# Second batch of a two-batch attention block: normalized and transposed one tile per head, staged in DRAM and loaded back, where it was done in one run of steps ahead of its first projection

**Trace summary.** One profiled execution on the slowest core, in us unless ns is written; L12 is line 12 of the kernel. 1 busy time (PEld: TensorE's weight loads), 2 busy tenths in 40 slices (PEclk: granted clock), 3 DMA queues, 4 the chain that ended last, 5 costly groups with the idle time before them and its releaser, 6 DMA issues. The chain is left out here.

```text
span 1193.8 us, 15854 instructions
## 1 busy us (share of the span) xinstructions
PE 1116.9 (94%) x5551; PEld 890.3 (75%) x5551; DVE 938.6 (79%) x1250; ACT 646.9 (54%) x833; POOL 832.1 (70%) x839
## 2 busy tenths in 40 slices
PE   4989999999999998889999999999999988779996
PEld 4878888888888887788888888888887777344443
DVE  7778888885888997758888888688887777877773
ACT  3476566664666666545666666556676655311110
POOL 3697888785878885587888888667976555135552
PEclk9999999999999998999999999999999999889998
DMA  5020000001000000000200000100000207758871
GB/s 194 19 90 26 27 18 19 18 27 37 18 18 27 19 19 18 18 27 19 96 28 18 26 19 27 27 19 18 27 19 18 80 9 296 316 205 307 305 275 38
DMA packets 31150, 84.63 MB, mean 71 GB/s; under 512 B 6871, under 2 KB 7383, under 8 KB 26848
## 3 DMA queue, kind: packets, MB, share of 16 engines
q1 hardware_dynamic: 22416, 66.23, 16.5%
q0 software_dynamic: 7168, 12.60, 3.1%
q10 hardware_dynamic: 1488, 4.78, 1.0%
HBM read 79.40 MB, written 16.78 MB: 81 GB/s over the span
## 5 line engine op out<-in xcount | busy, mean ns | idle before, releaser
L1355 POOL TENSOR_TENSOR psums<-psums,probs 128x512 f32<-128x512 f32 (+3 forms) x256 | 265.7, 1038 | 74.7 <-ACT probs L761 60.3
L758 ACT ACTIVATE probs<-probs 128x1024 f32<-128x1024 f32 (+1 forms) x160 | 155.9, 975 | 177.8 <-DVE probs L990 177.3
L996 DVE TENSOR_TENSOR p_lo<-probs,p_hi 128x1024 fp32r<-128x1024 f32 (+1 forms) x160 | 194.9, 1218 | 19.7 <-ACT p_hi L771 19.0
L1037 DVE SCALAR_TENSOR_TENSOR acc<-work,rinv,acc 128x512 f32<-128x512 f32 x248 | 179.6, 744 | 31.7 <-PE work L489 31.1
L771 ACT ACTIVATE p_hi<-probs 128x1024 fp32r<-128x1024 f32 (+1 forms) x160 | 155.0, 969 | 68.3 <-POOL probs L1345 48.0
L761 ACT ACTIVATE probs<-probs 128x1024 f32<-128x1024 f32 (+1 forms) x160 | 156.2, 976 | 5.2
L487 PE MATMUL ctx_ps<-p_hi,v_hi 128*128 128x512 f32 (+3 forms) x384 | 131.4, 342 | 7.6 <-DVE p_lo L996 7.3
L487 PE MATMUL work<-xt_hi,w_hi 128*128 128x512 f32 x320 | 129.7, 405 | 6.3 <-DVE xt_lo L1018 4.2
L487 PE MATMUL score_ps<-q_hi,k_hi 128*128 128x512 f32 (+3 forms) x384 | 133.4, 348 | 0.3 <-POOL k_lo L1333 0.3
L488 PE MATMUL score_ps<-q_lo,k_hi 128*128 128x512 f32 (+3 forms) x384 | 133.3, 347 | 0.0
L489 PE MATMUL score_ps<-q_hi,k_lo 128*128 128x512 f32 (+3 forms) x384 | 133.2, 347 | 0.0
(11 more groups left out here) (148 smaller groups left out, 2383.6 us busy)
## 6 DMA issues: line engine op xcount, KB each, us to landing
mask<-masks_dram SPq DMA_DIRECT2D x32, 1024.0 KB, 8.5
w_in<-w_dram SPq DMA_DIRECT2D x45, 256.0 KB, 2.7
wo_in<-wo_dram SPq DMA_DIRECT2D x32, 256.0 KB, 2.7
rows_scratch<-acc SPq DMA_DIRECT2D x2, 2048.0 KB, 8.4
rows_scratch<-late_rows ACTq DMA_DIRECT2D x2, 2048.0 KB, 15.7
acc<-x_dram SPq DMA_DIRECT2D x1, 2048.0 KB, 8.4
acc<-x_dram SPq DMA_DIRECT2D x6, 256.0 KB, 6.0
weight_t<-weight_dram SPq DMA_DIRECT2D x1, 1024.0 KB, 5.2
```

The costliest lines, as they stand in the source:

```text
L758: f(probs[:, s, 0:w_], probs[:, s, 0:w_], ACT.Tanh, scale=1.0 / (TANH_CAP * DH ** 0.5)).then_inc(tanhed, 1)
L996: v.tensor_tensor(p_lo[:, s, 0:w_], probs[:, c % P_SLOTS, 0:w_], p_hi[:, s, 0:w_].bitcast(F32), ALU.subtract).then_inc(p_split_lo, 1)
L1037: v.scalar_tensor_tensor(out=to, in0=work[:, i % 2, :], scalar=rinv[:, t:t + 1], in1=tile, op0=ALU.mult, op1=ALU.add).then_inc(bank_read, 1)
L1355: p.tensor_tensor(sums, sums, a, ALU.add).then_inc(p_added, 1)
```

**Starting point.**

| what | value |
|---|---|
| median of three runs (range) | 1194.02 us (1192.52 to 1198.68) |
| profiled execution: its own time, its span | 1195.59 us, 1193.8 us |
| granted TensorE clock, mean over the span | 0.981 |
| TensorE matmul busy | 1116.9 us, 94% |
| VectorE, ScalarE, GpSimd busy | 938.6, 646.9, 832.1 us |
| DMA moved | 84.63 MB, mean 71 GB/s |

**Reference program.**

```python
def _layernorm(x, axis=-1, eps=1e-05):
    m = jnp.mean(x, axis=axis, keepdims=True)
    v = jnp.var(x, axis=axis, keepdims=True)
    return (x - m) / jnp.sqrt(v + eps)

def _L0_attn_ref(hidden_states, Wq, Wk, Wv, Wo, bo):      # B, T, D = 2, 1024, 512; H, G = 16, 4
    q = (hidden_states @ Wq).reshape(N, t, H, DQ).transpose(0, 2, 1, 3)
    k = (hidden_states @ Wk).reshape(N, t, G, DQ).transpose(0, 2, 1, 3)
    v = (hidden_states @ Wv).reshape(N, t, G, DV).transpose(0, 2, 1, 3)
    ...
    scores = 30.0 * jnp.tanh(scores / 30.0)
    ...
    probs = jax.nn.softmax(scores, axis=-1)
    ctx = jnp.einsum('bhts,bhsd->bhtd', probs, v)
    ctx = ctx.transpose(0, 2, 1, 3).reshape(N, t, H * DV)
    return ctx @ Wo + bo
...
x = x + _L0_attn_ref(_layernorm(x, axis=-1), ...)
x = x + _L0_ffn_ref(_layernorm(x, axis=-1), ...)
```

**Patch.** The statistics of the second batch move from heads 2 to 9 to heads 1 to 3, three tiles to a head. Each of heads 5, 6 and 9 to 14 normalizes one tile ("xn") ahead of its unit 1, transposes it ("ln") behind unit 2 and its first output tile, and splits it into `turned_hi` and `turned_lo` instead of `xt_hi` and `xt_lo`; both go out to a scratch tensor in DRAM, 256 KB each. Once head 14's second projection is done and all stores have landed, four transfers of 1 MB each load `xt_hi` and `xt_lo` back, first both halves for the first 512 positions. In head 15 the first projection for head 16 stands behind unit 1 instead of unit 0, the second stays behind unit 3; the split of the next V weights in head 15 stands at unit 2 instead of unit 3.

```diff
@@ -66,14 +66,13 @@
     return WEIGHTS.index((batch, kind, i))
 
 
-LN_HEAD, LN_STATS, LN_ROOT = 14, 2, 11
+
+LN_HEADS = [5, 6, 9, 10, 11, 12, 13, 14]
+LN_STATS, LN_ROOT = 1, 3
 L2_STATS, L2_ROOT, L2_NORM, L2_HEAD = 18, 26, 27, 28
 
 
 EXTRA = {
-    (LN_HEAD, 1): [("xn", 0), ("xn", 1)], (LN_HEAD, 2): [("ln", 0)], (LN_HEAD, 3): [("xn", 2), ("ln", 1)],
-    (LN_HEAD, 4): [("xn", 3), ("ln", 2)], (LN_HEAD, 5): [("xn", 4), ("ln", 3)], (LN_HEAD, 6): [("xn", 5), ("ln", 4)],
-    (LN_HEAD, 7): [("xn", 6), ("ln", 5)], (LN_HEAD + 1, 0): [("xn", 7), ("ln", 6)], (LN_HEAD + 1, 1): [("ln", 7)],
     (LN_ROOT, 8): [("var1", 0)], (LN_ROOT + 1, 4): [("root1", 0)], (LN_ROOT + 1, 8): [("norm1", 0)],
     (L2_ROOT - 1, 8): [("var2", 0)], (L2_ROOT, 4): [("root2", 0)], (L2_ROOT, 8): [("norm2", 0)],
     (L2_NORM, 2): [("x2", 0)], (L2_NORM, 4): [("x2", 1)], (L2_NORM, 6): [("x2", 2)], (L2_NORM, 7): [("x2", 3)],
@@ -84,7 +83,8 @@
     (L2_HEAD + 2, 2): [("lt", 1)], (L2_HEAD + 2, 4): [("pick", 0)], (L2_HEAD + 3, 2): [("rk", 0), ("slots", 0)],
 }
 for t in range(NT):
-    EXTRA.setdefault((LN_STATS + t, 8), []).insert(0, ("st1", t))
+    EXTRA.setdefault((LN_STATS + t // 3, 8), []).insert(0, ("st1", t))
+    EXTRA[(LN_HEADS[t], 1)], EXTRA[(LN_HEADS[t], 3)] = [("xn", t)], [("ln", t)]
     EXTRA.setdefault((L2_STATS + t, 8), []).insert(0, ("st2", t))
 PICK_HEAD = L2_HEAD + 2
 
@@ -105,8 +105,8 @@
     x = [EXTRA.get((h, i), []) for i in range(9)]
     if v:
         early, late = [[], []], q
-    elif h == LN_HEAD + 1:
-        early, late = [q[0], []], [[], q[1]]
+    elif h == H - 1:
+        early, late = [[], q[0]], [[], q[1]]
     else:
         early, late = q, [[], []]
     return (x[0] + s[0] + early[0] + c[0] + x[1] + s[1] + early[1] + c[1] + v + x[2] + s[2] + total + o[0] + late[0]
@@ -140,7 +140,7 @@
     if h < HEADS - 1:
         late = h and h % (2 * REP) == 0
         for n in range(2):
-            found[4 if h == LN_HEAD + 1 and n else 3 + n if late else 1 + n].append((h, "q", n))
+            found[3 + n if late else 2 + 2 * n if h == H - 1 else 1 + n].append((h, "q", n))
             if h % REP == REP - 1:
                 found[3 + n].append((h, "k", n))
     return found
@@ -156,7 +156,7 @@
     if h < HEADS - 1 and h % REP == REP - 1:
         found[0] = w_of("k", (h + 1) // REP)
     if h < HEADS - 1 and (h + 1) % (2 * REP) == 0:
-        found[3 if h == LN_HEAD + 1 else 2] = w_of("v", (h + 1) // REP)
+        found[2] = w_of("v", (h + 1) // REP)
         found[4] = w_of("v", (h + 1) // REP + 1)
     return found
 
@@ -182,7 +182,7 @@
 
 
 def block_kernel(nc, x, w, wo, bo, cosines, sines, negslopes, reach_near, reach_far, ident_in, token_in, spare_in,
-                 slot_ids_in, expert_ids_in, earlier_in, router, weight, scale, masks, rows_d, out):
+                 slot_ids_in, expert_ids_in, earlier_in, router, weight, scale, masks, rows_d, turned_d, out):
     ctx = ExitStack()
     with ctx:
         room = nc.sbuf_usable_end - nc.sbuf_base - 96
@@ -218,7 +218,9 @@
         slopes = sb("slopes", [P, H])
 
         r0 = place[0]
-        xnorm = sb("xnorm", [P, 2, D])
+
+        xnorm = at(place[0], "xnorm", [P, D])
+        turned = [sb("turned_lo", [P, DC, P], F32R), sb("turned_hi", [P, DC, P], F32R)]
         bo_t = sb("bo_t", [P, D])
         place[0] = r0
         logits_x = sb("expo", [P, NT, E])
@@ -338,6 +340,7 @@
         wo_split_last = sem("wo_split_last")
         ln_step, ln_root, ln_normed = sem("ln_step"), sem("ln_root"), sem("ln_normed")
         ln_turned, ln_hi, ln_lo = sem("ln_turned"), sem("ln_hi"), sem("ln_lo")
+        turned_stored, turned_in = sem("turned_stored"), [sem(f"turned_in{i}") for i in range(2)]
         bank_filled, bank_read, bank_copied = sem("bank_filled"), sem("bank_read"), sem("bank_copied")
         bias_added = sem("bias_added")
         rope_sum, rope_hi, rope_lo = sem("rope_sum"), sem("rope_hi"), sem("rope_lo")
@@ -433,6 +436,20 @@
                         load_w(hooks[u] + 1)
                 if h == 0:
                     sp.dma_start(acc[:, NT:TILES, :], x_rows[1]).then_inc(x_in_second, 16)
+                if h in LN_HEADS:
+                    t = LN_HEADS.index(h)
+                    sp.wait_ge(bank_read, EMPTIED[JOB[LN_JOB[t]]])
+                    for i in range(2):
+                        sp.dma_start(turned_d[i][:, :, t * P:(t + 1) * P], turned[i][:, :, :].bitcast(F32)
+                                     ).then_inc(turned_stored, 16)
+                if h == H - 2:
+
+                    sp.wait_ge(bank_filled, JOB[(h, "q", 1)] + 1)
+                    sp.wait_ge(turned_stored, 16 * 2 * NT)
+                    for half in range(2):
+                        pos = slice(half * 512, half * 512 + 512)
+                        for i, dst in enumerate((xt_lo, xt_hi)):
+                            sp.dma_start(dst[:, :, pos].bitcast(F32), turned_d[i][:, :, pos]).then_inc(turned_in[half], 16)
                 if h == H + 1:
                     sp.wait_ge(bank_read, EMPTIED[JOB[(H, "out", NT - 1)]])
                     sp.dma_start(table[:, 0:NT, D:ROW], acc[:, 0:NT, :]).then_inc(x1_stored, 16)
@@ -642,7 +659,7 @@
                         apply_v(h * NU + n)
                     elif kind == "q":
                         if h == H - 1:
-                            pe.wait_ge(bank_read, EMPTIED[JOB[LN_JOB[4 * n + 3]]])
+                            pe.wait_ge(turned_in[n], 32)
                         project(i, w_of("q", h + 1), n)
                     elif kind == "k":
                         project(i, w_of("k", (h + 1) // REP), n)
@@ -655,7 +672,7 @@
                         project_out(i, h - 1, n)
                     elif kind == "ln":
                         pe.wait_ge(ln_normed, NT // 2 + n + 1)
-                        turn(bank(i), xnorm[:, n % 2, :]).then_inc(bank_filled, 1)
+                        turn(bank(i), xnorm[:, :]).then_inc(bank_filled, 1)
                     elif kind == "r2":
                         turn_normed(i, n)
                     elif kind == "lg":
@@ -834,13 +851,14 @@
                         if n == NT // 2 - 1:
                             split_w(weights[-1])
                     elif kind == "xn":
-                        if n > 1:
-                            act.wait_ge(bank_filled, JOB[LN_JOB[n - 2]] + 1)
+                        if n:
+                            act.wait_ge(turned_stored, 16 * 2 * n)
                         act.wait_ge(ln_step, STEPS_1)
-                        norm(xnorm[:, n % 2, :], acc[:, NT + n, :], 1, n, ln_normed)
+                        norm(xnorm[:, :], acc[:, NT + n, :], 1, n, ln_normed)
                     elif kind == "ln":
                         act.wait_ge(bank_filled, i + 1)
-                        keep_turned(n, work[:, i % 2, :])
+                        f(turned[1][:, :, :], work[:, i % 2, :].rearrange("p (c n) -> p c n", c=DC), ACT.Copy
+                          ).then_inc(ln_hi, 1)
                     elif kind == "x2":
                         act.wait_ge(ln_step, STEPS_2)
                         act.wait_ge(x1_stored, 16)
@@ -1122,7 +1140,8 @@
                         add_out(h, n)
                     elif kind == "ln":
                         dve.wait_ge(ln_hi, NT + n + 1)
-                        split_turned(n, work[:, i % 2, :]).then_inc(bank_read, 1)
+                        v.tensor_tensor(turned[0][:, :, :], work[:, i % 2, :].rearrange("p (c n) -> p c n", c=DC),
+                                        turned[1][:, :, :].bitcast(F32), ALU.subtract).then_inc(bank_read, 1)
                     elif kind == "st1":
                         dve.wait_ge(x_in_second, 16)
                         tile_stats(acc[:, NT + n, :], n)
...
+    args["turned_d"] = nc.dram_tensor("turned_scratch", (2, P, DC, T), F32, kind="Internal").ap()
```

**Estimate beforehand.** TensorE sets the pace in ordinary heads, but not in heads 14 and 15. The terms -11.3 + 2.4 + 3 gave -5.9 us, put at -7 as the clock may gain further: 1187 us, range 1181 to 1195.

**After the run.** New time over old: 1.0058, so slower.

| | before | after |
|---|---|---|
| median of seven runs each (range) | 1194.02 us (1192.52 to 1200.15) | 1201.61 us (1198.34 to 1204.57) |
| ratio to before, 95% interval | | 1.0058 (1.0032 to 1.0084) |
| profiled execution: time, span | 1195.59, 1193.8 us | 1203.2, 1201.1 us |
| granted TensorE clock over the span | 0.981 | 0.976 |

The account below looks back on a forecast made before the run.

Parts of the forecast that it names:

- strongest way to the other side: In-order engines lose 2 us in each of eight full heads, plus head 15's stall: 1202 us; slower had chance 0.11.
- The stall in head 15: V weights' split waits on ScalarE for the second projection; k projection's 1.6 us wait for the rotation grows about 3 us.
- The gain in heads 14 and 15: Moving the dense transposes out wins about 11.3 us beyond their work: 6.4 us idle and 4.9 us clock.
- The load from DRAM: The 4 MB reload starts some 15 us into head 14 and should be done before each projection needs its half.
- The full heads: Each of eight heads taking a tile may lose about 0.3 us as VectorE waits for one more copy, 2.4 in all.

**Why the prediction was wrong.**

Forecast was a gain of 7 us, to 1187 us, with 1202 us as the strongest way to the other side; measured were 1201.61 us, a ratio of 1.0058 (1.0032 to 1.0084) to the kernel before. The main cause: two steps that are not the transposes ate more than the change could win. The V weights' split in head 15, moved from unit 3 to unit 2, costs 5 to 6 us (5.0 in one series of runs), and the statistics, crowded into heads 1 to 3, cost 2 to 4 us; the forecast had 3 us for the first and nothing for the second. Beside that the gain itself, put at 11.3 us, came to 6 to 7. With the split put back alone the kernel took 1195.71 us; with the statistics left out alone, 1198.74; with both, 1193.73, where the kernel before took 1194.51 in the same series.

- **The statistics' move was not in the sum at all.** Put alone into the kernel before, it made that slower to 1198.37 us (ratio 1.0036, 1.0020 to 1.0053). Three statistics in a row (1.87 us, where one took 0.68) stand ahead of the bias of the next head's first unit; GpSimd came 1.5 us later to the output weights of head 3, TensorE stood idle for 0.93 us behind its sums, and its clock fell to 1.2 GHz right behind (0.86 over 12 us, 1.7 us lost). Beside the kernel with the V split put back, leaving the statistics out saved 2.0 us. So a term of 2 to 4 us was put at nothing: an operation that moved between heads counted as free, though at the end of a head the other engines are waiting for VectorE's next result, however much idle time VectorE has on average (25 of 29 us busy).
- **The stall in head 15 had the right mechanism and too small a price.** Forecast was that the split waits for the second projection on ScalarE, and that VectorE's split and rotation come late behind it, so that the k projection waits 3 us longer. The wait went from 1.6 to 4.6 us, just that. But the kernel gained 5.0 us when the split was put back (1198.74 to 1193.73 us with the statistics left out in both), so a wait that grew by 3.0 us cost 5.0. The clock is the likely rest: over the 12 us from the start of the k projection on, the granted clock is 0.87 and 0.75 in the two kernels with the 4.6 us wait and 1.00 in all four with 1.6 us, 1.6 to 3.0 us lost. Over the whole of head 15 the clock differs between two executions with the same program there (0.96 in the kernel before, 0.91 in it with the statistics moved), so no more than this is put down to the split. The Trainium skill says of ScalarE, VectorE and GpSimd that their queues are strict first-in, first-out (TensorE: Matmul & The Clock Gate, the table at its head). The trace agrees: ScalarE sat idle for 7.6 us in front of the weight split, and the split of unit 2's probabilities, next in its list, ran 5.4 us later in head 15 than in the kernel with the weight split put back behind it.
- **The gain in heads 14 and 15 was put too high.** This is the largest miss in size. Forecast were 11.3 us beyond the transposes' own work: 6.4 of idle time and 4.9 of clock. The stretch is measured from VectorE's one reciprocal in head 14 to the one in head 16. With both losses undone it is 8.6 us shorter than in the kernel before (84.5 to 75.9). About 2.8 us of that are transposes that left it: ordinary heads got longer by about 0.47 us for a tile, and six of the eight tiles left the stretch (one stood ahead of it before, one is still in it). So 5.8 us were won beyond the work; in the trace with the split alone put back it is 10.1 - 2.8 = 7.3 us. Neither half came in full: idle time went from 11.1 to 7.5 us, since a new wait of 2.9 us for the load from DRAM came in, and the clock still lost 1.8 us in one of these traces and 3.6 in the other, where it had lost 5.2.
- **The load from DRAM was not in time.** Forecast was that it is done before the projections need it. TensorE waited 2.8 us for the first half in the changed kernel, and 2.9 to 3.1 us in each kernel with the same load. The last tile's stores were issued at 473.7 us, the loads from 477.4 us on, and the first projection could start at 485.8.
- **The full heads paid about what was forecast, but not in the way it was.** Forecast were 0.3 us in each of eight heads, 2.4 in all. From head 5 to 14 the changed kernel takes 4.9 us longer, of which about 2.8 are the transposes of six tiles more, so about 2.0 us is a loss. Of that 1.6 is in head 5 alone, where VectorE waited 2.8 us for ScalarE's copy, and 0.4 in head 11; the other heads lost nothing that can be seen. That the sum came out near is luck. The strongest way to the other side came to the right time, 1202 us, for a wrong reason: the heads that take a tile did not lose 2 us each.

Beyond the transposes' work that moved, the terms by the runs are -5.8 to -7.3 for heads 14 and 15, +2.0 for the tiles, +5 for the split, +2 to +4 for the statistics: +2 to +5 us, against the measured 6.9 (3.8 to 10.0 by the interval of the ratio). The first two are read from single traces, the last two are differences between kernels of 12 runs or more each. The upper part of the measured difference is not accounted for. The profiled execution of the changed kernel lost 3.4 us more behind head 27, in a part that the change does not touch; the other four kernels measured here did not show this, and its cause stays open. That each hole of TensorE was what lowered the clock is read from the order in the traces and from the pairs of kernels; it was not tested by itself, and a hole of about 0.15 us behind the sums of head 4 stood ahead of a drop in one trace and of none in another.

**What to carry to other kernels.**

Before a stage is moved, list each instruction that changes its place on an in-order engine, also those that only came along, and ask what stands right behind it and what that releases: here 1.2 us at the wrong point of a head, and a split one unit too early, together cost 7 to 9 us, more than the stage could win. A mean busy share does not tell this; the timeline at that point does. A term that leaves TensorE idle by 1 to 3 us more should be priced with the clock that is lost behind it: in the traces here 1.7 us behind a hole of 0.93 us, and 1.6 to 3.0 us behind a wait that grew by 3.0.

**What the runs showed of the hardware.**

A hole of 0.93 us, together with the 16 matmuls of one column ahead of it (1.84 us), was followed within 0.8 us (in another kernel 1.5 us) by matmuls of 0.63 instead of 0.39 us, at the lower clock, at a place where the kernel before, with the same 16 matmuls and no hole, kept the full clock. Behind a wait of 1.6 us at the k projection the clock stayed full for the next 12 us in four kernels; behind one of 4.6 us at the same place it was 0.87 and 0.75 in two. The executions of one kernel spread by 5 to 9 us (the kernel before 1191.55 to 1198.11 in 35 runs); over the seven runs of the changed kernel the span goes with the granted clock, from 1196.4 us at 0.982 to 1202.5 at 0.973, though not strictly (1202.6 at 0.975).
